# Leaky sums made by one ScalarE function, bends moved to ScalarE, two semaphores for the operand halves, and another order of rows

## The edit

- The additive rows: `left` and `right` are stored unscaled, and ScalarE makes the whole leaky sum with one Prelu. GpSimd's mask_row is removed. VectorE adds the bf16 mask itself, as it did for the other rows; for ADD2 it first adds the closed diagonal to a 128 x 128 part of the PSUM tile.
- bend_block (the leaky function on the heads' results) goes from VectorE to ScalarE as a Prelu that also adds the bias, which GpSimd no longer adds.
- halves_in becomes two semaphores, one for each operand buffer.
- The order of a turn: the first three pairs of ADD2 stand before two pairs of heads each, in every turn as before in the last one. Head 3 ends at position 93, and the steps of the next projections (last + 1 and on) move with it. ADD2 ends last before GAT2.

```diff
@@ loop_order
     second, heads = pairs_of(ADD2, 0), heads[22:]
+    order += [pair for i in range(3) for pair in [second[i]] + heads[2 * i:2 * i + 2]]
     if last_turn:
-        return order + [pair for i in range(3) for pair in [second[i]] + heads[2 * i:2 * i + 2]] + second[3:]
-    return order + taking_turns(second, heads + following) + following[len(second) - len(heads):]
+        return order + second[3:]
+    return order + taking_turns(second[3:7], following) + second[7:]
@@ semaphores; mirror_halves
-        halves_in = sem("halves_in")
+        halves_in = [sem(f"halves_in{i}") for i in range(2)]
-                                     own_columns(of, own, unit, g, side).bitcast(F32)).then_inc(halves_in, 16)
+                                     own_columns(of, own, unit, g, side).bitcast(F32)).then_inc(halves_in[PROJ[unit]], 16)
@@ GpSimd
-            def mask_row(row):
-                if row.t == 0:
-                    wait(sr_c)
-                if row.unit == ADD2:
-                    drain_link(pool)
-                    nc.gpsimd.tensor_tensor(shut[:], ident[:], shut_by[:, row.t:row.t + 1].to_broadcast([P, P]),
-                                            ALU.mult)
-                wait(tr_c, tr_c.n + NC * (row.slot_user + 1))
-                masked = nc.gpsimd.tensor_tensor(rows[:, row.slot, :], sr[:], mask[:, row.t, :], ALU.add)
-                if row.unit == ADD2:
-                    drain_link(pool)
-                    own = rows[:, row.slot, row.t * P:(row.t + 1) * P]
-                    masked = nc.gpsimd.tensor_tensor(own, own, shut[:], ALU.add)
-                masked.then_inc(mr_ready, 1)
@@ GpSimd, finish
-                    nc.gpsimd.tensor_tensor(dst, dst, ob[:].rearrange("p r n -> p (r n)"), ALU.mult)
-                    drain_link(pool)
-                    nc.gpsimd.tensor_scalar(dst, dst, bhs[:, unit:unit + 1], None, ALU.add).then_inc(out_done, 1)
+                    nc.gpsimd.tensor_tensor(dst, dst, ob[:].rearrange("p r n -> p (r n)"), ALU.mult)\
+                      .then_inc(out_done, 1)
@@ TensorE
-                    halves_c.n += 64
+                    halves_c[PROJ[unit]].n += 64
-                    wait(halves_c)
+                    wait(halves_c[i])
@@ ScalarE
-                    nc.scalar.mul(ls[:, unit - ADD1, blocks].unsqueeze(2), pair[:, :, D:D + 1], 1.0 - SLOPES[unit])
+                    nc.scalar.copy(ls[:, unit - ADD1, blocks].unsqueeze(2), pair[:, :, D:D + 1])
-                    nc.scalar.mul(sr[:, cols], px[:], SLOPES[unit]).then_inc(sr_ready, 1)
+                    nc.scalar.copy(sr[:, cols], px[:]).then_inc(sr_ready, 1)
+            def bend_block(row):
+                part = zt[:, row.unit, (row.t + 1 - CH) // 2:(row.t + 1) // 2, :]
+                wait(out_c, out_c.n + row.pair + 1)
+                nc.scalar.activation(part, part, ACT.Prelu, scale=1.0, bias=bhs[:, row.unit:row.unit + 1],
+                                     alpha=0.2).then_inc(z_ready, 1)
-                nc.scalar.activation(pss[:, cols], sr[:, cols], ACT.Relu, scale=(1.0 - slope) / slope,
-                                     bias=ls[:, row.unit - ADD1, row.t:row.t + 1]).then_inc(lift_ready, 1)
+                nc.scalar.activation(pss[:, cols], sr[:, cols], ACT.Prelu, scale=1.0,
+                                     bias=ls[:, row.unit - ADD1, row.t:row.t + 1],
+                                     alpha=SLOPES[row.unit]).then_inc(lift_ready, 1)
@@ ScalarE, at the end of each step
+                    finished = segment.row(s - 8)
+                    if finished and finished.unit < H and finished.t % CH == CH - 1:
+                        bend_block(finished)
@@ VectorE, masked_scores
-                    if not row.gat:
-                        wait(mr_c, mr_c.n + row.nth + 1)
-                    elif row.slot_user >= 0 or tr_c.n:
+                    if row.slot_user >= 0 or tr_c.n:
                         wait(tr_c, tr_c.n + NC * (row.slot_user + 1))
+                if row.unit == ADD2 and row.t * P // HALF == half:
+                    own = pss[:, row.t * P:(row.t + 1) * P]
+                    nc.vector.scalar_tensor_tensor(out=own, in0=ident[:], scalar=shut_by[:, row.t:row.t + 1],
+                                                   in1=own, op0=ALU.mult, op1=ALU.add)
+                    drain_link(dve)
                 nc.vector.tensor_tensor_reduce(
-                    out=scores, in0=pss[:, cols], in1=mask[:, row.t, cols] if row.gat else scores,
+                    out=scores, in0=pss[:, cols], in1=mask[:, row.t, cols],
@@ VectorE, after copy_tile(turned, 1)
-                part = zt[:, row.unit, (row.t + 1 - CH) // 2:(row.t + 1) // 2, :]
-                wait(out_c, out_c.n + row.pair + 1)
-                nc.vector.scalar_tensor_tensor(out=part, in0=part, scalar=0.2, in1=part, op0=ALU.mult,
-                                               op1=ALU.max).then_inc(z_ready, 1)
```

More of the change, by code:

```diff
@@ L707, in attention_layers @@
         ob = sb("ob", [P, 2, D], F32)
-        shut = sb("shut", [P, P], BF16)
         nm = sb("nm", [P, NB, 2], F32)
@@ L755, in attention_layers @@
         lift_ready = sem("lift_ready")
-        mr_ready = sem("mr_ready")
         scores_read = sem("scores_read")
@@ L871, in _ @@
                 sp.wait_ge(xin_in[c], 16 * 2 * B)
-            sp.wait_ge(halves_in, 128 * (H + 1) * B)
+            for i in range(2):
+                sp.wait_ge(halves_in[i], 128 * B * sum(user == i for user in PROJ.values()))
         @block.gpsimd
@@ L880, in _ @@
             rc_c = Count(rc_ready)
-            sr_c = Count(sr_ready)
-            tr_c = Count(tr_ready)
-            mr_c = Count(mr_ready)
             def wait(count, n=None):
@@ L909, in run_task @@
                       .then_inc(x_done if unit == ADD2 else x_ready, 1)
-                elif name == "r":
-                    sr_c.n += 1
             def each(v):
                 return v[:].unsqueeze(1).to_broadcast([P, CH, D])
-            def mask_row(row):
-                if row.t == 0:
-                    wait(sr_c)
-                if row.unit == ADD2:
-                    drain_link(pool)
-                    nc.gpsimd.tensor_tensor(shut[:], ident[:], shut_by[:, row.t:row.t + 1].to_broadcast([P, P]),
-                                            ALU.mult)
-                wait(tr_c, tr_c.n + NC * (row.slot_user + 1))
-                masked = nc.gpsimd.tensor_tensor(rows[:, row.slot, :], sr[:], mask[:, row.t, :], ALU.add)
-                if row.unit == ADD2:
-                    drain_link(pool)
-                    own = rows[:, row.slot, row.t * P:(row.t + 1) * P]
-                    masked = nc.gpsimd.tensor_tensor(own, own, shut[:], ALU.add)
-                masked.then_inc(mr_ready, 1)
             def finish(row):
@@ L955, in run_segment @@
                 for s in segment.steps:
-                    row = segment.row(s + 1)
-                    if row and not row.gat and row.t > 0:
-                        mask_row(row)
                     if segment.finished(s):
@@ L962, in run_segment @@
                         run_task(*task)
-                    if row and not row.gat and row.t == 0:
-                        mask_row(row)
                 copied_c.n += segment.pairs
                 rc_c.n += segment.pairs
-                tr_c.n += NC * segment.blocks
-                mr_c.n += segment.adds
             run_segments(run_segment)
@@ L980, in _ @@
             hc_c = Count(hc_ready)
-            halves_c = Count(halves_in)
+            halves_c = [Count(halves_in[i]) for i in range(2)]
             hn_c = Count(hn_ready)
@@ L1272, in take_back @@
                                tile_of("back", row.pair)[:, 0:P]).then_inc(back_copied, 1)
+            def bend_block(row):
[3 more added lines that the diff above has]
+                                     alpha=0.2).then_inc(z_ready, 1)
             def lift_row(row, half):
-                slope = SLOPES[row.unit]
                 cols = slice(half * HALF, (half + 1) * HALF)
@@ L1405, in copy_tile @@
                                       tile_of("turn", row.k, q)[:].rearrange("p (j n) -> p j n", n=P)).then_inc(pt_dve, 1)
-            def bend_block(row):
-                part = zt[:, row.unit, (row.t + 1 - CH) // 2:(row.t + 1) // 2, :]
-                wait(out_c, out_c.n + row.pair + 1)
-                nc.vector.scalar_tensor_tensor(out=part, in0=part, scalar=0.2, in1=part, op0=ALU.mult,
-                                               op1=ALU.max).then_inc(z_ready, 1)
             def invert_sums(row):
@@ L1433, in run_segment @@
                     copy_tile(turned, 1)
-                    finished = segment.row(s - 8)
-                    if finished and finished.unit < H and finished.t % CH == CH - 1:
-                        bend_block(finished)
                     for task in segment.tasks_at(s):
```

## The computation

```
# layer 1: four heads of dot-product attention, then a second one (the kernel's unit GAT2)
h = einsum('bnc,hdc->bhnd', x, Wh)
out_h = softmax(where(mask, h @ h.T, -1e16)) @ h + bh
z = leaky_relu(concat(out_h), 0.2)
h2 = z @ Wo.T
z2 = leaky_relu(softmax(where(mask, h2 @ h2.T, -1e16)) @ h2 + bo, 0.2)     # then a norm
# layer 2 (ADD1, slope 0.01) and layer 3 (ADD2, slope 0.2): additive attention
e = left[:, :, None] + right[:, None, :]
e = where(e >= 0, e, slope * e)
out = softmax(where(mask, e, -big)) @ h
# the mask of layer 2 has its diagonal open; that of layer 3 is adj alone
```

## Baseline

| quantity | value |
|---|---|
| time, median of 3 | 5698.53 us |
| profiled execution: own time | 5694.06 us |
| profiled execution: span | 5692.3 us |
| mean granted TensorE clock | 0.973 of full |
| TensorE (PE) busy | 5277.2 us, 93% |
| VectorE (DVE) busy | 4418.0 us, 78% |
| ScalarE (ACT) busy | 3722.7 us, 65% |
| GpSimd (POOL) busy | 1940.8 us, 34% |
| share of PE in the chain that ended last | 75% |

### One profiled run, no edit

The page is one execution under the profiler, slowest core; times in us unless marked ns, Lnnn a source line. Parts: engine busy times, 40 slices in busy tenths (PEclk is TensorE's granted clock), DMA queues, the critical chain, the costliest instruction groups (busy, mean ns, idle before and its releaser), DMA issues.

```text
span 5692.3 us, 131823 instructions
## 1 busy us (share of the span) xinstructions
PE 5277.2 (93%) x52866; PEld 4523.5 (79%) x52866; DVE 4418.0 (78%) x7321; ACT 3722.7 (65%) x5489; POOL 1940.8 (34%) x1724
## 2 busy tenths in 40 slices
PE   8499999999999899999999999998999999999866
PEld 6388888878878788787888888787887878888755
DVE  5677678787787778877787877877788777877766
ACT  3266567675676757776576766767577766767665
POOL 4300024251243413333242522425133332424366
PEclk9799999999999999999999999999999999999988
DMA  5200000000000000000000000000000000000000
GB/s 177 61 16 11 18 9 9 9 11 18 9 13 7 13 14 13 13 7 15 15 9 9 11 18 9 13 5 14 15 13 12 7 15 14 9 9 5 13 1 5
DMA packets 135486, 94.35 MB, mean 17 GB/s; under 512 B 93792, under 2 KB 112864, under 8 KB 134880
## 3 DMA queue, kind: packets, MB, share of 16 engines
q1 hardware_dynamic: 134880, 85.92, 6.0%
HBM read 35.03 MB, written 8.91 MB: 8 GB/s over the span
## 4 chain that ended last, share of the span: by engine, by line
PE 75%; DVE 8%; issue 5%; ACT 4%; DVEq 2%; POOLq 1%; DMA 0%; SPq 0%; POOL 0%; ACTq 0%
PE po L1129 24%; PE ring L1102 24%; PE pss L1093 10%; PE pss L1094 10%; DVE rows L1392 3%; DVE pt L1404 3%; PE ring L1051 2%; ACT rows L1301 2%; PE ring L1117 2%; DVEq L311 2%; POOLq L311 1%; ACT pss L1283 1%; PE ring L1068 1%; DVE ha L1355 1%; PE ring L1061 1%
## 5 line engine op out<-in xcount | busy, mean ns | idle before, releaser
L1102 PE MATMUL ring<-ident,rows 128*128 128x128 f32 x14336 | 1942.0, 278 | 137.3 <-DVE pt L1404 85.0
L1301 ACT ACTIVATE rows<-rows,nm 128x2048 f32<-128x2048 f32 x896 | 1794.6, 2003 | 315.3 <-DVE nm L1392 310.4
L1404 DVE COPY pt<-ring 128x512 f32<-128x512 f32 x2048 | 1330.4, 685 | 840.4 <-PE ring L1102 834.0
L1102 PEld LDWEIGHTS ring<-ident,rows 128*128 128x128 f32 x14336 | 1606.1, 142 | 373.5 <-issue 204.5
L1129 PE MATMUL po<-pt,hn 128*64 128x128 f32 x28672 | 1776.8, 277 | 35.0 <-ACT zt L1260 22.5
L1129 PEld LDWEIGHTS po<-pt,hn 128*64 128x64 f32 x28672 | 1562.6, 138 | 190.2 <-issue 166.8
L1253 ACT COPY pt<-ring 128x512 f32<-128x512 f32 x1536 | 837.2, 588 | 771.8 <-PE ring L1102 761.5
L925 POOL TENSOR_TENSOR rows<-sr,mask 128x2048 f32<-128x2048 f32 x256 | 1052.2, 4112 | 416.9 <-PE ring L1102 410.6
L1093 PE MATMUL pss<-ha 128*128 128x512 f32 x2560 | 1068.7, 417 | 39.3 <-DMA ha<-hb 38.1
L1094 PE MATMUL pss<-ha,hb 128*128 128x512 f32 x2560 | 1015.1, 397 | 0.0
L1392 DVE CUSTOM_DVE_ANT_0 rows<-pss,mask,nm 128x1024 f32<-128x1024 f32 x640 | 821.5, 1284 | 89.3 <-issue 3.4
(11 more groups left out here) (109 smaller groups left out, 3291.2 us busy)
## 6 DMA issues: line engine op xcount, KB each, us to landing
hb<-ha SPq DMA_DIRECT2D x160, 128.0 KB, 2.3
ha<-hb SPq DMA_DIRECT2D x160, 128.0 KB, 2.3
adjb<-in_adj SPq DMA_DIRECT2D x32, 512.0 KB, 5.5
xb<-in_x SPq DMA_DIRECT2D x16, 256.0 KB, 2.9
x<-t SPq DMA_DIRECT2D x16, 256.0 KB, 2.4
xin<-x SPq DMA_DIRECT2D x32, 128.0 KB, 2.5
xb<-x SPq DMA_DIRECT2D x8, 512.0 KB, 3.9
out<-xb SPq DMA_DIRECT2D x32, 128.0 KB, 2.1
```

The source lines that it names most:

```text
L1102: last = nc.tensor.transpose(tile[:, r * P:(r + 1) * P], rows[:, row.slot, jb * P:(jb + 1) * P], ident[:])
L1301: nc.scalar.activation(rows[:, row.slot, :], rows[:, row.slot, :], ACT.Exp, scale=-1.0, bias=nm[:, row.place, 1:2], accum_out=rs[:, row.pl ...
L1404: nc.vector.tensor_copy(pt[:, CH * q:CH * (q + 1), row.k % SLOTS, :], tile_of("turn", row.k, q)[:].rearrange("p (j n) -> p j n", n=P)).the ...
```

## Timing with the edit

Change in run time: -1.6%.

| quantity | after |
|---|---|
| time, median of 4 | 5605.91 us (5600.03 to 5607.0), 92.7 less than the 5698.56 of before |
| ratio to before | 0.9837, 95% interval 0.982 to 0.9854 |
| profiled execution: time, span | 5605.99, 5604.2 us |
| mean granted TensorE clock | 0.978 |
| busy PE, DVE, ACT, POOL | 5262.9, 4332.8, 3770.6, 623.4 us |

A forecast was written before the change was run, and what follows sets the result against it. The prediction took TensorE to bound the loop, so the change pays only where TensorE stands still. It summed 5698.5 - 36 - 14 - 10 + 2 to 5638 us, with 8 chances in 10 between 5600 and 5674.

The forecast's parts named there:

- The waits for the copied halves: TensorE stands still 38.1 us in 8 waits; a semaphore per buffer and head 3 ending earlier return nearly all: -36 us.
- The clock at the hand-over: With less TensorE idling at hand-overs the granted clock stays up; 2 us counted in each of seven turns: -14 us.
- The masks inside turns: GpSimd's masks of 4.09 us within turns: called nearly hidden already, with no gain counted there.
- in the epilogue: VectorE waited 22.8 us for GpSimd over 26 rows; first masks of additive units and a little per row: -10 us.
- the hn transposes' 55.4 us of waits: TensorE's waits at the hn transposes, 55.4 us: claimed to mostly stay.
- The bends on ScalarE and the diagonal operation: 128 bends move to ScalarE, VectorE gets a diagonal operation in 128 rows; off the path in mixed rows: +2 us.
- The way to the slower side: Bends on ScalarE hold exponentials up, diagonal operations delay tile copies; eats the 60 us, about 5715; slower by over 0.2%: 0.05.

## Looking back

### Why the prediction was right on the outcome, and where terms of it failed

The kernel went from 5698.6 to 5605.9 us, 92.7 us less; the forecast was 5638 with a range down to 5600. The terms as written add up to 5640.5 and not to 5638, which changes nothing below. The direction and the range held, but partly by luck: the range was wide enough for the main cause, which the sum held at 10 us.

**Main cause.** Before, GpSimd added the mask to each additive row in 4.1 us, 256 times, and VectorE's operations with two SBUF inputs that began beside it stood until it was done: a subtraction of 0.69 us took 4.46, and the bends (the leaky function on the heads' results) took 871 ns in the mean where 418 is their time. Once in each of seven turns TensorE waited 5.65 to 6.34 us behind such a subtraction, where with the masks gone it waited 1.0 us at most at the same step. With the masks alone taken off GpSimd the kernel took 5623.8 us, 74.6 less. With the masks kept and nothing changed but the steps of three projections, so that their subtractions no longer met a mask, it took 32.0 us less; with the masks kept and the bends moved off VectorE, 29.7 less.

**The waits for the copied halves were to give 36 us.** Right in the mechanism, too large for the waits themselves: they fell by 25.4 us, from 38.1 to 12.7, because only six of the eight stood at a hand-over. With one semaphore put back in place of two the kernel was 35.7 us slower, of which 28.0 were these waits; that this is near 36 is chance.

**The clock at the hand-over was to give 14 more.** Right in the sum: the two semaphores and the new order alone gave 51.3 us, where 36 + 14 was said. In the six stretches with a hand-over TensorE was busy for 16.0 us less on the same matmuls and idle for 39.7 less, 13.8 of it outside the waits for the halves, which the prediction had not counted; the other stretches took 5.5 us more.

**The masks inside turns were called nearly hidden, and their removal was to give 10 us, in the epilogue.** This term failed. For the epilogue it was about right: 283.7 to 270.5 us. But it priced the masks only as something that VectorE waits for by semaphore. The first stretches of the turns, each from one additive unit's first sums to the next one's, became 58.9 us shorter, 53.9 with the masks' removal alone. The warning stood in the row of the hn transposes' 55.4 us of waits (they turn the heads' values), with one of 6.3 us, laid to VectorE's tile copies: the prediction had it mostly stay, and it fell to 20.8. A tile copy of 0.69 us does not make TensorE wait 6.3; the operation ahead of it in VectorE's queue does, and its own row shows a mean of 1041 ns beside a median of 690. The Trainium skill, page "GPSIMD Engine Reference", section "Key points", says that GpSimd shares its SBUF interfaces with VectorE and contends with its instructions with two SBUF inputs; the trace agrees, with 4.46 us against 0.69, and by that rule the term would have been sized from VectorE's rows and not from GpSimd's.

**The bends on ScalarE and the diagonal operation, off the path, were to cost 2 us in all.** Wrong: with the bends back on VectorE the kernel took 5583.8 us, 22.1 less than after. The bend stood at the end of a step on ScalarE, TensorE waited for it before seven projections, 15.9 us in all, and six of these took 5.2 to 5.4 us in place of 3.71. The diagonal operation took 0.35 us in each of 128 rows; it was not tried alone.

**The way to the slower side** was that bends on in-order ScalarE hold exponentials up and the diagonal operations delay tile copies, at some 75 us. A cost of bends on ScalarE was there, at 22.1, but by another way: the bend itself came late for the projection. TensorE's waits for tile copies did not grow (85.0 us before, 70.8 after).

Together: 74.6 for the masks, 40.0 more for the schedule on top of them (5623.8 to 5583.8), less 22.1 for the bends' move, makes 92.5. The parts overlap: the schedule gave 51.3 alone and 40.0 on top of the masks, and the bends' move gained 29.7 us beside GpSimd's masks in the old order and lost 22.1 without them in the new one. Why the second stretches of a turn are 2.7 us longer without masks (2231.2 against 2215.3 us for six, both in the new order and with the bends on VectorE) stays open; 10.3 of these 15.9 us are busy time of TensorE.

### What to carry to other kernels

Before an engine off the critical path is called free, compare the mean of the other engines' operations with their median: VectorE operations with two SBUF operands that run beside a long GpSimd one show the cost there, and a consumer's wait is then put down to the harmless operation behind them. A change of place that helps beside such a neighbour (here the bends, 29.7 us) should be tried again once the neighbour is gone and the order of work has changed: its gain may have gone with the one, and a cost have come with the other (22.1 us). A count shared by two buffers makes a reader of one wait for the other's writer when it comes close behind it, as here at each hand-over (4 to 5 us each time).

### What the runs showed of the hardware

- A VectorE operation with two SBUF inputs that began beside a GpSimd one stood until it ended: 4.46 us against 0.69, beside a mask of 4.39. The one that had begun 0.20 us before the mask kept its 0.68 us. Those with one SBUF or only PSUM inputs did not stand (683 ns beside a mask, 685 in all).
- ScalarE's Prelu over 128 x 1024 took 1122 ns, the Relu that it replaces 1120; each kernel, with exponentials between them, has one table load, of 1.3 us.
- A bend of 128 x 256 in SBUF took 518 ns on ScalarE and 421 on VectorE (medians).
- After a wait of 2.72 us, 64 small matmuls took 5.21 us at a granted clock of 0.70; after one of 0.28 us they took 3.71 us at 1.00.
